# Normalisation and expert selection spread over the pairs of an attention loop

**Trace summary.** One profiled execution on the slowest core, in us unless ns is written; L12 is line 12 of the kernel. 1 busy time (PEld: TensorE's weight loads), 2 busy tenths in 40 slices (PEclk: granted clock), 3 DMA queues, 4 the chain that ended last, 5 costly groups with the idle time before them and its releaser, 6 DMA issues.

```text
span 598.2 us, 13626 instructions
## 1 busy us (share of the span) xinstructions
PE 569.2 (95%) x4273; PEld 472.4 (79%) x4273; DVE 524.4 (88%) x1725; ACT 460.0 (77%) x1384; POOL 444.0 (74%) x510
## 2 busy tenths in 40 slices
PE   4898999999999999999989879999999999999987
PEld 3787899999999999999876457777777777777776
DVE  4978788889888988888877999999999999999992
ACT  2687999998999999999777855866866866866942
POOL 6677577766787666877627579788798798798891
PEclk9998999999999999999998899999999999999999
DMA  8930000000000000000001110110100102000000
GB/s 270 376 148 0 2 3 2 1 3 2 2 3 1 2 3 2 2 1 3 1 2 72 35 36 1 36 36 0 35 26 9 35 16 80 0 9 11 0 10 18
DMA packets 14459, 19.33 MB, mean 32 GB/s; under 512 B 1458, under 2 KB 12226, under 8 KB 13636
## 3 DMA queue, kind: packets, MB, share of 16 engines
q1 hardware_dynamic: 14404, 18.64, 9.2%
HBM read 12.87 MB, written 1.57 MB: 24 GB/s over the span
## 4 chain that ended last, share of the span: by engine, by line
PE 82%; DVE 6%; ACT 5%; issue 2%; POOL 2%; DMA 1%; SPq 0%; DVEq 0%; ACTq 0%; POOLq 0%
PE psum L1285 15%; PE psum L1513 7%; PE psum L1295 7%; PE psum L1376 6%; PE psum L1357 6%; PE psum L1507 6%; PE psum L1306 6%; PE psum L1329 6%; PE psum L1487 5%; PE psum L1316 5%; PE psum L1370 3%; PE psum L1341 3%; PE psum L1494 3%; PE psum L1241 2%; PE psum L1501 1%
## 5 line engine op out<-in xcount | busy, mean ns | idle before, releaser
L474 POOL TENSOR_TENSOR pxy<-epx 128x1024 f32<-128x1024 f32 x48 | 91.4, 1925 | 2.8 <-ACT epx L1013 2.8
L488 POOL TENSOR_TENSOR wh<-wh 128x1024 f32<-128x1024 f32 x34 | 80.4, 2364 | 2.3 <-DVE wh L862 1.4
L375 POOL TENSOR_TENSOR pbias<-dist,slope 96x292 f32<-96x292 f32 x64 | 75.9, 1186 | 7.7 <-DVE rowmin L638 3.0
L360 POOL TENSOR_TENSOR rn<-rn,half 128x12 f32<-128x12 f32 x32 | 73.5, 2297 | 2.7
L1285 PE MATMUL psum<-Wq_sb,xnT_all 128*128 128x128 f32 x384 | 62.4, 286 | 1.4 <-ACT xnT_all L1094 1.1
L862 DVE SCALAR_TENSOR_TENSOR wh<-psum,gsil 128x1024 f32<-128x1024 f32 x48 | 58.2, 1215 | 4.7 <-ACT gsil L1160 2.9
L1285 PE MATMUL psum<-Wkv_sb,aT_all 128*128 128x128 f32 x384 | 59.4, 278 | 0.0
L965 ACT ACTIVATE up_sb<-up_sb,rowmin 96x98 f32<-96x98 f32 (+1 forms) x128 | 51.7, 407 | 5.2 <-DVE rowmin L638 5.2
L965 ACT ACTIVATE S<-S,rowmin 96x98 f32<-96x98 f32 (+1 forms) x128 | 51.7, 407 | 5.0 <-DVE rowmin L638 5.0
L1285 PEld LDWEIGHTS psum<-Wq_sb,xnT_all 128*128 128x128 f32 x384 | 51.3, 194 | 5.2 <-issue 1.7
L847 DVE TENSOR_TENSOR pxy<-psum,pxy 128x2048 f32<-128x2048 f32 x24 | 53.8, 2280 | 0.0
(11 more groups left out here) (165 smaller groups left out, 1556.1 us busy)
## 6 DMA issues: line engine op xcount, KB each, us to landing
oTs<-oT SPq DMA_DIRECT2D x8, 512.0 KB, 3.5
Wkv_sb<-Wkv SPq DMA_DIRECT2D x2, 1024.0 KB, 11.1
oT<-patches SPq DMA_DIRECT2D x4, 384.0 KB, 5.6
out<-hid SPq DMA_DIRECT2D x12, 128.0 KB, 1.7
Wq_sb<-Wq SPq DMA_DIRECT2D x1, 1024.0 KB, 8.4
Wout_sb<-Wout SPq DMA_DIRECT2D x1, 1024.0 KB, 12.9
Wup_sb<-WupT SPq DMA_DIRECT2D x1, 1024.0 KB, 14.7
down_sb<-downT SPq DMA_DIRECT2D x1, 1024.0 KB, 16.1
```

The source lines that it names most:

```text
L360: nc.gpsimd.tensor_tensor(rn[:], rn[:], half[:, 0:4 * TPG], ALU.pow).then_inc(a_rn, 1)
L375: nc.gpsimd.tensor_tensor(pbias[:, hh, :], dist[:], slope[:, bass.ds(m * 2 + hh, 1)].broadcast_to([QB, SC]), ALU.mult).then_inc(a_bias, 1)
L474: nc.gpsimd.tensor_tensor(pxy[:, h], e[:, h * EX:(h + 1) * EX].unsqueeze(2).broadcast_to([P, EX, NKEY]), e[:, RH * EX + h * NKEY:RH * EX + ...
L488: nc.gpsimd.tensor_tensor(wh[:, into, :], wh[:, into, :], wh[:, other, :], ALU.add).then_inc(f_sum, 1)
```

**Starting point.**

| | value |
|---|---|
| median of three runs | 599.81 us |
| the profiled execution's own time | 600.0 us |
| its span in the trace | 598.2 us |
| TensorE matmul busy (PE) | 569.2 us, 95% |
| VectorE busy (DVE) | 524.4 us, 88% |
| ScalarE busy (ACT) | 460.0 us, 77% |
| GpSimd busy (POOL) | 444.0 us, 74% |
| chain that ended last, by engine | PE 82%, DVE 6%, ACT 5% |

**Task.**

```python
h = tokens(x)                          # patches -> layernorm -> matmul -> layernorm
h = concatenate([h, txt], axis=1)      # 8 images x 192 rows of 256
h = h + attn(layernorm(h))             # 16 heads; queries from a second layernorm of the same rows:
    # xn = layernorm(x)*g+b ; q = l2norm(xn @ Wq) ; k, v = x @ Wkv ; ALiBi, causal softmax ; @ Wout
h = h + ffn(layernorm(h))
    # sim = keys . (W_q h)             4 heads, two sides (x, y) of 64 keys
    # top 8 of each side, 64 sums of pairs, top 8 of those -> experts (of 1024)
    # w = silu((h . down_embed[e]) * softmax(scores)) ; experts = sum w * up_embed[e]
    # out = silu(h @ W_up.T) @ W_down.T + experts
```

**Patch.** The fourth group's two normalisations (`block_norm`, `second_norm`) and their four transposes and copies leave the prologue: one piece for each of pairs 0 to 6, through bank 2. Output projections of tiles 0 and 1 go to pairs 16 and 24, statistics to 17 and 25, tile 0's transpose to 20 and scores to 21, again through bank 2. Tile 0's selection is cut over pairs 22 to 30. Its products on GpSimd, which stood in the first feed-forward step, go behind pairs 29 and 30. Tile 1's tops go from the first feed-forward step to pair 31. The tiles of the selection get SBUF of their own, or places in the shared region in another order.

```diff
+        LAST = GROUPS * PAIRS - 1
+        HID, STATS, TRANS, SCORES = (16, 24), (17, 25), 20, 21
 # GpSimd
             inv_norms(2)
-            first_rstd(3)
-            nc.gpsimd.iota(ioy[:], ...)
...
+                    if n0 + m == 0:
+                        first_rstd(3)
+                        pool.wait_ge(g_rstd, 4 * GROUPS)
+                    if n0 + m == 1:
+                        nc.gpsimd.iota(ioy[:], ...)
+                    k = n0 + m
+                    if k in STATS:
+                        ffn_norm(STATS.index(k))
+                        pool.wait_ge(f_rstd, 3 * STATS.index(k) + 3)
+                    if k == LAST - 5:
+                        negatives(0)
+                    if k == LAST - 2:
+                        counts(0)
+                        probabilities(0, 0)
+                        probabilities(0, 1)
+                        pool.wait_ge(f_px, 2)
+                    if k == LAST - 1:
+                        probabilities(0, 2)
+                        probabilities(0, 3)
...
+                if b and not c:      # step(-1)
+                    return
 # VectorE
+            def behind_minima(k):
+                if k in STATS:
+                    ffn_stats(STATS.index(k))
+                if k == 22:
+                    key_tops(0, 0, range(0, 4))
+                if k == 23:
+                    candidates(0)
+                if k == 26:
+                    without_best(0, range(0, 2))
+            def before_copies(k):
+                if k in (1, 2, 3):
+                    block_norm(3, (k - 1,))
+                if k == 22:
+                    key_tops(0, 0, range(4, 8))
+                if k == 23:
+                    key_indices(0, 0, range(0, 2))
+                if k == 24:
+                    key_indices(0, 0, range(2, 8))
+                if k in HID:
+                    ffn_hid(HID.index(k), 2)
+                if k in STATS:
+                    ffn_mean(STATS.index(k))
+                if k == 25:
+                    best_pairs(0)
+                if k == 26:
+                    without_best(0, range(2, 4))
+                if k == 28:
+                    chosen_pairs(0)
+                if k == 29:
+                    pair_counts(0)
+            def behind_copies(k):
+                if k == 28:
+                    chosen_rows(0)
+                if k == 29:
+                    key_distances(0)
+                    rank_keys(0)
+                if k == LAST - 1:
                     probs_copy(k, 0)
                     row_factor(k + 1, 0)
-                    key_tops(0, 0)
-                    candidates(0)
+                    rank_rows(0)
                     row_factor(k + 1, 1)
                     probs_copy(k, 1)
-                    key_indices(0, 0)
-                    best_pairs(0)
-                    without_best(0)
+                    softmax_sum(0)
                     return
+                if k == LAST:
+                    probs_copy(k, 0)
+                    key_tops(1, 1)
+                    probs_copy(k, 1)
+                    return
...
-            block_norm(3)
             qk_norms(3)
 # ScalarE, pair k
+                if k == TRANS: fT_copy(0, 0, 2)
+                if k == SCORES: sim_copy(0, 0, 2)
+                if k == 28: indices(0)
+                if 3 <= k <= 6: last_group_copy(k)
                 if c1:
                     exps(k + 1, 1, 1 - s)
+                if k == 29: fT_copy(1, 1, 1)
+                if k == 30: sim_copy(1, 1, 1)
...
+                if k == 28: key_exps(0, 0)
+                if k == 29: pair_exps(0, 0)
...
+                if k < TPG: second_norm(3, (k,))
+                if k - 1 in STATS: ffn_norm(STATS.index(k - 1))
 # ScalarE, prologue
-            second_norm(3)
             queries_T(2)
             qk_copies(2, 0)
-            keys_T(3)
             exps(1, 0, 1)
-            queries_T(3)
 # TensorE, pair k
+                if k in HID or k in (TRANS, SCORES):
+                    pe.wait_ge(a_V, 4 * k + 4)
+                if k in HID: out_projection(HID.index(k), 2)
+                if k == TRANS: f_T(0, 2)
+                if k == SCORES: key_scores(0, 0, 2)
+                if 3 <= k <= 6: last_group_T(k)
                 if m4 is not None:
                     project_qk(...)
-                if k == 0: queries_T(3, (7, 2))
-                if tile == 0: out_projection(0, 0)
-                if tile == 1: out_projection(1, 1); f_T(0, 0)
+                if k == 29: f_T(1, 1)
...
+                    if k in (3, 6): pe.wait_ge(g_xT, 2 * GROUPS - 1 + (k == 6))
+                    if k in (4, 5): pe.wait_ge(g_aT, 2 * GROUPS - 7 + k)
+                    if k in HID: pe.wait_ge(f_hid, HID.index(k) + 1)
+                    if k == TRANS: pe.wait_ge(f_fT, 1)
+                    if k == SCORES: pe.wait_ge(f_sim, 1)
                     project_v(k + 1, m1)
...
-                if tile == 1: key_scores(0, 0, 0)
-                if tile == 2: f_T(1, 1)
...
-                if tile == 3: key_scores(1, 1, 1)
+                if k == 29: key_scores(1, 1, 1)
 # TensorE, prologue
             qk_T(2, 0)
-            keys_T(3, (7, 2))
```

More of the change, by code:

```diff
@@ L89, in build_program @@
         sim = sb("sim", [P, 2, 2, RH, NKEY])
+        top = sb("top", [P, 2, RH, TOPK])
+        tix = sb("tix", [P, 2, RH, TOPK], u32)
+        cand = sb("cand", [P, RH, TOPK, TOPK])
+        cand2 = sb("cand2", [P, RH, TOPK, TOPK])
+        best = sb("best", [P, RH, TOPK])
+        negs = sb("negs", [P, 3 * RH])
+        ntop = negs[:, 0:2 * RH].rearrange("p (a h) -> p a h", h=RH)
+        nbest = negs[:, 2 * RH:3 * RH]
         oT = sb("oT", [P, PAIRS, TILES * P])
@@ L145, in build_program @@
         phase.close()
-        act = tmp("act", [P, 2, FC, P])
         pxy = tmp("pxy", [P, RH, EX, NKEY])
-        wT = tmp("wT", [P, EC, P])
-        top = tmp("top", [P, 2, RH, TOPK])
-        tix = tmp("tix", [P, 2, RH, TOPK], u32)
+        epx = tmp("epx", [P, 2, RH * (EX + NKEY + TOPK * TOPK + TOPK)])
+        dif = tmp("dif", [P, RH, NKEY, TOPK], fp16)
+        ohx = tmp("ohx", [P, RH, EX, TOPK])
+        nr = tmp("nr", [P, RH, NKEY + EX], fp16)
+        chosen = tmp("chosen", [P, RH, TOPK, TOPK])
+        chov = tmp("chov", [P, RH, TOPK, TOPK])
         tixf = tmp("tixf", [P, RH, TOPK])
         tiy = tmp("tiy", [P, RH, TOPK], fp16)
[L154 to L157, removed]
         count = tmp("count", [P, RH, TOPK])
-        epx = tmp("epx", [P, 2, RH * (EX + NKEY + TOPK * TOPK + TOPK)])
-        ntop = tmp("ntop", [P, 2, RH])
-        nbest = tmp("nbest", [P, RH])
+        over = tmp("over", [P, RH, TOPK])
         zs = tmp("zs", [P, RH])
@@ L164, in build_program @@
         dl = tmp("dl", [P, RH])
[L165 to L169, removed]
+        act = tmp("act", [P, 2, FC, P])
+        wT = tmp("wT", [P, EC, P])
         nrT = tmp("nrT", [NKEY + EX, RH, P], fp16)
@@ L441, in pair, with probabilities, counts @@
                 null_values(k + 1, m1, 1 - s)
+            prob_slot = [0]
+            def probabilities(t, h):
+                pool.wait_ge(f_exp, EXPS * t + 2 * h + 2)
+                if not isinstance(t, int) or t > 0:
+                    pool.wait_ge(f_sil, 4 * t + h - 3)
+                e = epx[:, t % 2 if isinstance(t, int) else prob_slot[0], :]
+                nc.gpsimd.tensor_tensor(
+                    pxy[:, h], e[:, h * EX:(h + 1) * EX].unsqueeze(2).broadcast_to([P, EX, NKEY]),
+                    e[:, RH * EX + h * NKEY:RH * EX + (h + 1) * NKEY].unsqueeze(1).broadcast_to([P, EX, NKEY]),
+                    ALU.mult).then_inc(f_px, 1)
+            def counts(t):
+                wait_alone(pool, f_tix, 2 * t + 1, "pool")
+                nc.gpsimd.tensor_scalar(over[:], tixf[:], float(EX), None, ALU.is_ge).then_inc(f_over, 1)
+                pool.wait_ge(f_ohx, 3 * t + 1)
+                pool.wait_ge(f_cnt, t + 1)
+                nc.gpsimd.tensor_tensor(ohx[:], ohx[:], count[:].unsqueeze(2).broadcast_to([P, RH, EX, TOPK]),
+                                        ALU.mult).then_inc(f_ohx, 1)
+                pool.wait_ge(f_over, t + 1)
+                if not isinstance(t, int) or t > 0:
+                    pool.wait_ge(f_last, t)
+                nc.gpsimd.tensor_tensor(chov[:], chosen[:], over[:].unsqueeze(3).broadcast_to([P, RH, TOPK, TOPK]),
+                                        ALU.mult).then_inc(f_ohx, 1)
             def operand_v(k, g):
@@ L459, in group @@
                          not last or m + 3 < PAIRS)
-                    if last and PAIRS - 4 <= m < PAIRS - 2:
-                        ffn_norm(m - (PAIRS - 4))
-                        pool.wait_ge(f_rstd, 3 * (m - (PAIRS - 4)) + 3)
+                    if n0 + m == 0:
+                        first_rstd(3)
+                        pool.wait_ge(g_rstd, 4 * GROUPS)
+                    if n0 + m == 1:
+                        nc.gpsimd.iota(ioy[:], pattern=[[32, NKEY], [1, TOPK]], base=1, channel_multiplier=0,
```

(144 more changed lines are left out.)

35 lines of the change are left out of this document (7 added, 28 removed).

**After the run.** Change in run time: +1.2%.

| | before | after |
|---|---|---|
| median, us | 599.83 (599.3 to 600.5, 4 runs) | 607.12 (605.31 to 607.75, 4 runs) |
| ratio to before | | 1.0123 [1.0103, 1.0143] |
| the profiled execution, and its span, us | 600.0, 598.2 | 607.75, 606.0 |
| PE busy, us | 569.2 | 570.9 |
| DVE busy, us | 524.4 | 526.5 |

What follows compares the result with a forecast made beforehand. TensorE was taken to bound the attention pairs, so only its idle or low-clock time could be won. Start 2.7 + end 2.4 + last pairs 0.5 - cost 0.8 = 4.8 us, so 595.0 us, range 591.5 to 598.6.

Steps and rivals of the forecast that it cites:

- the last four pairs: Last four attention pairs: VectorE gets more work than TensorE has left; slow expert dots either way, -1 to +2, taken 0.5 us.
- The end: Selection after the pairs: earlier products and gates cut idle before the third count and VectorE's later stand; 2.4 us gain counted.
- The start: Before the first pair and next 5 us: TensorE's wait for the fourth group's normalisation and low clock go; 2.7 of 3.3 us.
- The cost term: Attention pairs: selection pieces meet VectorE's spare 1 us a pair, bank 2 handed over in eight pairs more; 0.8 us loss.
- The other side: Pieces delay TensorE in sixteen pairs, last pairs wait for distances and ranks: 8 + 2 against 5, about 604 us; slower 0.09.

**Why the prediction was wrong.**

The forecast was 595.0 us in 591.5 to 598.6, and the kernel took 607.12.

**The step that failed: the last four pairs.** The prediction saw that TensorE is full in the attention pairs and that its work is moved and not removed, and saw that the projections would no longer fill the last pairs. It put no price on that work in the pairs that took it in, and gave the last four pairs a net change of -1 to +2 us, taken as 0.5, as if they would shorten by what was taken out of them. Measured, the moved work cost 8.8 us in the full pairs (3.5 for each output projection, 1.8 for the transpose and the scores of tile 0), and the last four pairs with what stands before the first dense matmul took 34.1 us for 34.3. They gave back 0.2 of 8.8 us, so this term was about -8.6 and not 0.5. That is the main cause: work of TensorE was taken out of the thin end of the pipeline, where its removal freed little, and put into full pairs, where it costs all of its time. With the two projections moved alone the kernel took 603.83 us, 0.5% over the kernel before (0.3 to 0.7%): in its trace 6.9 us went into full pairs, and pairs 28 to 30 gave back 2.6. Pair 31 gave back 1.3 more, with TensorE's expert dots at 3.62 us for 5.32, and the feed-forward lost 1.5 again.

**Why the last pairs did not shorten.** TensorE's idle time there rose from 1.9 to 7.4 us, most of it waits for VectorE, and its mean granted clock fell from 0.95 to 0.90. A part that a run isolates is an overlap: the first two products of GpSimd, put behind pair 29, fell on VectorE's four divides, which took 3.40 us; one divide took 1.90 us, the shortest 0.31. With these two products one pair later the kernel took 603.92 us, 0.65% over the kernel before for 1.23%, so about 3.5 us of the 7.3. In the traces 1.6 us of this lie in pair 29 itself; 1.7 us are the expert dots (3.62 us for 5.32), and why these ran faster is not shown. The Trainium skill, SBUF — State Buffer, section "Who interferes with whom", has VectorE and GpSimd share a port pair as an exclusive lock, where the one that issues first blocks the other for its whole instruction; the trace agrees, with a divide of 1.90 us and, in the same stretch, a product of 3.89 us for 1.90. The prediction priced the products by their 3.74 us on GpSimd alone, and not by what lies on VectorE beside them. The three parts that were run apart (the start, 1.7 us faster; the projections, 3.1 slower; the overlap, 3.5 slower) make 4.9 of the 7.3 us if they add up, which no run shows. The transpose and the scores of tile 0 were not moved alone, and the rest stays open.

**The end: 2.4 us forecast, none measured.** The gates did move up, and VectorE then waited 3.07 us for the third output projection, as foreseen. But from the first dense matmul to the third count it takes 14.33 us for 14.35, and TensorE's wait before that count is 2.24 us for 2.35, not 1.5. The 1.80 us that the chain of waits shows as "issue" was read as a wait for ScalarE. It is VectorE's own comparison, which in both kernels takes 2.38 us beside GpSimd's products of the next tile and ends 0.5 us behind the second of them; the median of the twelve tiles is 0.68 us. An earlier input does not shorten it. Beside products in the last pair of the kernel before it took 0.95 us, so the price depends on where the two meet.

**The start: 2.7 us forecast, 0.1 measured in the profiled execution.** The wait and the low clock before pair 0 went, and more than forecast: pair 0's output is copied 6.4 us earlier, of which 1.0 is scatter of the prologue and 5.4 the move. What the step left out is the other end of the move. ScalarE makes the third piece only behind pair 2's output copy, so TensorE stands 2.04 us idle at pair 3, and its six groups of projections then take 4.3 us for 2.7 at a granted clock of 0.66; from pair 2's copy to pair 3's 3.8 us are lost. Pairs 1 and 2 lose 0.6 more, and pairs 4 to 9 lose 0.9, with the moved transposes in pairs 4 to 6. In three other kernels with the same move the clock stayed at 1.00 behind the same wait, and the start gained 1.7 us. With the fourth group's normalisation moved alone the kernel took 598.22 us, 0.28% under the kernel before (0.08 to 0.47%). With the third piece behind pair 1, on top of the later products, distances and ranks, one traced execution gained 1.9 us more at pair 3, yet the median of seven (604.12 us) is not under that without it (603.82).

**The cost term, 0.8 us forecast, none measured for the selection.** Pairs 17 to 19, 22, 23 and 25 to 27 grow by 0.04 us at most. VectorE's spare time took the pieces of about 1 us, and six index searches (1.2 us) stand in the pair that a projection lengthened. What handing over bank 2 costs by itself is not shown.

**The other side.** The way named for a slower kernel was half a microsecond in each of sixteen pairs (8 us, which did not happen) and the thinned last pairs waiting for distances and ranks (2 us, the right place, sized far too small). Its own terms, 8 + 2 us against 5, make about 605 us and not the 604 named; that this lies near the measured 607.12 is luck, as most of it is the part that did not happen. Distances and ranks themselves are not shown to cost time: with them in pair 31 besides the later products the kernel took 603.82 us for 603.92, since the dense matmuls behind then ran at a granted clock of 0.73 for 1.00.

**What to carry to other kernels.**

In the thin ends of a software pipeline, work of its full engine can cost less than in the steady part (here two projections cost 2.6 us in pairs 28 to 30 and 6.9 us in full pairs): before taking such work out, ask what the stretch is bound by without it, and count the move at full price in the steady pairs. Price an operation on GpSimd by the VectorE operations that will lie beside it, and look at both in one timeline. A piece that is moved later gets a new deadline; look up which act of its engine it now stands behind. Before a gain of 1 us is read from two traces, compare the work ahead of the edit: here 1.0 of 1.1 us had been there before it.

**What the runs showed of the hardware.**

- Who pays for an overlap of VectorE and GpSimd changes with their timing: in two kernels with the same order of work up to there, the four divides took 3.40 us beside products of 5.78, and 5.08 us beside products of 3.78.
- In five kernels with the same work up to there TensorE stood idle for the same 2.04 us at pair 3. In two of the traces a granted clock of 0.66 (over 5 us) followed, in three 1.00; 2.7 us of projections became 4.3. At the first dense matmuls a granted clock of 0.73 for 1.00 made 5.29 us of 3.84 and gave back a gain of 1.2 us.
- The prologue alone scatters by 1.6 us: its second block of patch matmuls started between 14.46 and 16.06 us in eight traces, and in the six with the first half of the change pair 0's output copy followed 47.5 us later each time.
